# A gather kernel on one core: four gathers of 128 rows issued as eight of 64

## The chip, the cores and the metric

The kernel runs on one core of one Trainium2 chip. The metric is the device time of one execution in microseconds; the median of the runs counts. POOL is GpSimd, which issues the gathers here; SP is SyncE, DVE VectorE, ACT ScalarE, PE TensorE.

## What is computed

A recommendation model, batch 512. For each sample 26 fields of 32 numbers are looked up in 26 tables (`e`), two layers multiply fields pair by pair and weigh the products, and three dense layers follow. Cut to what matters:

```python
e = jnp.stack([tbl_0[ids[:, 0]], ..., tbl_25[ids[:, 25]]], axis=1)      # 512 x 26 x 32
x1 = einsum('bik,bjk,hij->bhk', e, e, W1) + b1
x2 = einsum('bik,bjk,hij->bhk', x1, e, W2) + b2
z = sum(concatenate([x1, x2], axis=1), axis=-1)                        # 512 x 256
h = maximum(concatenate([z, dense_ctx], axis=1) @ W_top1 + b_top1, 0)
h = maximum(h @ W_top2 + b_top2, 0)
y = h @ W_top3
```

## The kernel before, in words

The batch goes in four blocks of 128 samples, one sample to a partition. All engines have a program of their own and meet at semaphores. What follows is what bears on the change.

SP loads the indices of block 0 into `idx[:, 0, :]` (L266), then half of W2 (L267), W1 (L268), the indices of the other blocks (L269), `b1` (L271) and `dense_ctx` (L272); the weights of the dense layers come later (L274 to L281).

POOL gathers. One call of `gather` (L295) is one indirect DMA at L296: it takes 128 row numbers, one from each partition, and brings 128 rows of 128 bytes from the table of field f to `emb[:, f, :]`; when it has landed it adds 16 to the field's own semaphore `s_emb[f]`. Block 0 is 26 such calls in a row (L308), with the numbers straight from `idx`. The blocks after it are a loop (L310) whose body is two parts of 13 fields; each part waits until VectorE has copied its numbers to `idx_now` (`s_idx`, L302), which VectorE does when it has turned field 12 and field 25 of the block before (L466). So POOL issues 104 gathers one after another, in the order of the blocks and fields.

VectorE waits for each field (`turn`, L460) and transposes it into `embT` (L461); `multiply` (L473) makes the products of pairs in `pairs`, and `diag`, the other operand of the matmuls, is filled from `embT` by ScalarE (L345, blocks 0 and 1) or VectorE (L487; the last field directly from `emb`, L518, blocks 2 and 3). In block 0 VectorE also makes the matmul weights: after field 25 is turned and the last products are made, it waits for the 26 copies of F (`s_F`, L655), which ScalarE takes from TensorE's results at L353, and adds and copies them (`join_cross` and `join_own`, L553 to L595) before it turns the first field of block 1.

TensorE multiplies W1 and W2 into F (L714) while block 0 is gathered. For each block it then makes the sums over pairs (L729), weighs them (L749 to L768) and runs the dense layers (L794, L803, L811). The sums of a block start when all its fields are in `diag`.

Of the kernel before, what the change touches and what calls it, by code (L numbers as in the profile page):

```python
# [28 lines left out]
I32 = mybir.dt.int32  # L29
# [3 lines left out]
P = 128  # L33
# [9 lines left out]
def dlrm_tower(nc, dense, ids, tables, W_top1, b_top1, W_top2, b_top2, W_top3, W1, b1, W2, b2, out):  # L43
    BATCH, ND = dense.shape
    NF = ids.shape[1]
# [46 lines left out]
    def rows_of(s):  # L92

        ends = [row + end - first for _, first, end, slot, row in MOVES if slot == s]
        if N_OWN <= s < N_OWN + SHORT:
            ends = [ALONE + tri(SHORT)]
        return max(ends + [tri(OWN[s] + 1) if s < N_OWN else NP + 1])
# [19 lines left out]
    SPREAD_TO = [HALF, 19, 23, NF - 1]  # L117
    PACK_AT = [8, 11]

# [3 lines left out]
    with ExitStack() as ctx:  # L126
        def sb(name, shape, dt=F32):
            return ctx.enter_context(nc.sbuf_tensor(name, shape, dt))
# [4 lines left out]
        def sem(name):  # L133
            return ctx.enter_context(nc.semaphore(name))

        idx = sb("idx", [P, BLOCKS + 1, NF], I32)
        idx_now = sb("idx_now", [P, NF], I32)
        emb = sb("emb", [P, NF, K])
        embT = sb("embT", [P, ROWS, NF])
        diag = sb("diag", [P, ROWS, NF + 1, QUARTERS])  # L140
# [43 lines left out]

        s_ids = sem("s_ids")
        s_more_ids = sem("s_more_ids")
        s_w1 = sem("s_w1")
        s_w2 = sem("s_w2")
        s_dense = sem("s_dense")
# [4 lines left out]
        s_emb = [sem(f"s_emb{f}") for f in range(NF)]  # L194
# [69 lines left out]
        @block.sync  # L264
        def _(sp):
            sp.dma_start(idx[:, 0, :], ids[0:P, :]).then_inc(s_ids, 16)  # L266
            sp.dma_start(room_w[0:P // 2, 0:H * NF], W2.rearrange("h i l -> h (i l)")[0:P // 2, :]).then_inc(s_w2, 16)  # L267
            sp.dma_start(w1_nat[:, :, :], W1).then_inc(s_w1, 16)  # L268
            sp.dma_start(idx[:, 1:BLOCKS, :],  # L269
                         ids[P:BATCH, :].rearrange("(q p) f -> p q f", p=P)).then_inc(s_more_ids, 16)  # L270
            sp.dma_start(w1f[:, FW - 1:FW], b1.rearrange("(p o) -> p o", o=1)).then_inc(s_w1, 16)  # L271
            sp.dma_start(dense_nat[:, :, 0:ND], dense.rearrange("(q p) d -> p q d", p=P)).then_inc(s_dense, 16)  # L272
            sp.wait_ge(s_F_ps, 1)
            sp.dma_start(top1[:, :, :], W_top1[0:2 * P, :].rearrange("(c p) n -> p c n", p=P)).then_inc(s_top, 16)  # L274
            sp.dma_start(top1d[0:ND, :], W_top1[2 * P:2 * P + ND, :]).then_inc(s_top, 16)
            sp.dma_start(top1d[ND:ND + 1, :], b_top1.rearrange("(o n) -> o n", o=1)).then_inc(s_top, 16)
            sp.dma_start(top2[:, :, :], W_top2.rearrange("(c p) n -> p c n", p=P)).then_inc(s_top, 16)
            sp.dma_start(b2_sb[:, :], b2.rearrange("(p o) -> p o", o=1)).then_inc(s_top, 16)
            with nc.allow_non_contiguous_dma(reason="a few hundred words"):
                sp.dma_start(bt2[:, :], b_top2.rearrange("(c p) -> p c", p=P)).then_inc(s_top, 16)  # L280
                sp.dma_start(top3[:, :], W_top3.rearrange("(c p) o -> p (c o)", p=P)).then_inc(s_top, 16)  # L281
            with nc.sync.Fori(0, BLOCKS) as b:
                sp.wait_ge(s_y, b + 1)
                sp.dma_start(out[bass.ds(b * P, P), :].rearrange("p o -> o p"), y[:, :]).then_inc(s_out, 16)
            sp.wait_ge(s_out, 16 * BLOCKS)


        @block.gpsimd
        def _(pool):
            nc.gpsimd.memset(ident[:, :], 0.0).then_inc(s_ident0, 1)  # L290
            pool.wait_ge(s_ident0, 1)
            nc.gpsimd.affine_select(out=ident[:, :], in_=ident[:, :], compare_op=ALU.not_equal, fill=1.0, base=0,
                                    pattern=[[-1, P]], channel_multiplier=1).then_inc(s_ident, 1)

            def gather(f, rows):  # L295
                nc.gpsimd.indirect_dma_start(emb[:, f, :], None, tables[f],  # L296
                                             bass.IndirectOffsetOnAxis(ap=rows, axis=0)).then_inc(s_emb[f], 16)

            def gathers(b):
                for part in range(len(PARTS) - 1):  # L300

                    pool.wait_ge(s_idx, (b - 1) * (len(PARTS) - 1) + part + 1)  # L302
                    pool.sem_inc(s_room, 1)
                    for f in range(PARTS[part], PARTS[part + 1]):
                        gather(f, idx_now[:, f:f + 1])

            pool.wait_ge(s_ids, 16)
            for f in range(NF):  # L308
                gather(f, idx[:, 0, f:f + 1])
            with nc.gpsimd.Fori(1, BLOCKS) as b:  # L310
                gathers(b)

# [132 lines left out]
        def _(dve):  # L445
# [11 lines left out]

            def turn(b, f):

                dve.wait_ge(s_emb[f], 16 * (b + 1))  # L460
                nc.vector.transpose(embT[:, :, f], emb[:, f, :]).then_inc(s_turned, 1)  # L461
                if f + 1 in PARTS:

                    fields = slice(PARTS[PARTS.index(f + 1) - 1], f + 1)
                    ids_next = idx[:, bass.ds(b + 1, 1), fields].rearrange("p o f -> p (o f)")
                    nc.vector.tensor_copy(idx_now[:, fields], ids_next).then_inc(s_idx, 1)  # L466

            def multiply(b, f):

                c, j = divmod(f, HALF)  # L470
                f0 = HALF * c
                dve.wait_ge(s_turned, NF * b + f + 1)
                last = nc.vector.tensor_tensor(pairs[c][:, :, tri(j):tri(j + 1)], embT[:, :, f0:f + 1],  # L473
                                               embT[:, :, f:f + 1].to_broadcast([P, ROWS, j + 1]), ALU.mult)
                if j == HALF - 1:
                    last.then_inc(s_pairs, 1)

            def add_alone():

                nc.vector.tensor_copy(pairs[1][:, :, ALONE:ALONE + HALF], embT[:, :, 0:HALF])  # L480

            def spread(b, f0, f1):

                dve.wait_ge(s_turned, NF * b + f1)
                for q in range(QUARTERS):
                    quarter = slice(q * ROWS, (q + 1) * ROWS)
                    last = nc.vector.tensor_copy(diag[quarter, :, f0:f1, q], embT[quarter, :, f0:f1])  # L487
                return last

            def products(b, c, first=0, end=HALF):  # L490

                for j in range(first, end + (end == HALF)):
                    f = HALF * c + j
                    if j < HALF:
                        turn(b, f)
                    if j == 0 and c == 1:
                        add_alone()
                    elif j > 0:
                        multiply(b, f - 1)

            def start_block(b):

                dve.wait_ge(s_pairs, NCH * b)

            def start_pairs(b, c):

                dve.wait_ge(s_T_ps, NG * b - NG + GROUPS * (c + 1))

            def work_on(b):

                start_block(b)
                for f in range(NF + 1):
                    if f == NF - 1:

                        dve.wait_ge(s_emb[f], 16 * (b + 1))
                        for q in range(QUARTERS):
                            quarter = slice(q * ROWS, (q + 1) * ROWS)
                            last = nc.vector.transpose(diag[quarter, :, f, q], emb[quarter, f, :])  # L518
                        last.then_inc(s_diag, 1)
                    if f < NF:  # L520
                        turn(b, f)
                    if f == 0:
                        start_pairs(b, 0)
                    if f + 1 in SPREAD_TO:
                        n = SPREAD_TO.index(f + 1)
                        if n == 0:
                            dve.wait_ge(s_T_ps, NG * b)
                        spread(b, SPREAD_TO[n - 1] if n else 0, f + 1)
                    if f > 0:
                        multiply(b, f - 1)  # L530
                    if f == HALF:
                        start_pairs(b, 1)
                        add_alone()
                    if f in PACK_AT:
                        pack(dve, nc.vector.tensor_copy, b - 1, PACK_AT.index(f))
# [103 lines left out]
            f = HALF + EARLY  # L639
# [42 lines left out]
            with nc.vector.Fori(2, BLOCKS) as b:  # L682
                work_on(b)
# [194 lines left out]
```

## Time and profile before

| | |
|---|---|
| two runs | 180.65 and 180.95 us, median 180.8 us |
| the profiled execution: its span, first to last instruction | 181.5 us |
| mean granted TensorE clock | 0.906 |
| busy: PE, DVE, ACT, POOL | 142.8, 107.8, 93.5, 115.7 us |
| instructions of POOL | 110 |
| gathers, bytes each | 104, 16 KB |

The span comes from one profiled execution, the runs are others; of the profiled execution no other time than its span is given. In a row of the trace, a time is counted from the span's first instruction. DMA-issuing instructions of SP and ACT are listed for their queues (SPq) and don't count as busy; POOL's do.

### The profile page before, as it was taken

The page shows a single profiled execution, that of the slowest core. Times are in us where ns is not written, and L with a number is a line of the kernel's source. Part 1 is how long each engine was busy: PE and PEld are TensorE (multiplying, and loading weights), DVE is VectorE, ACT ScalarE, POOL GpSimd, SP SyncE. Part 2 cuts the span into 40 slices and gives each one's busy share as a digit, 9 for nine tenths or more (in the row PEclk, how much of TensorE's full clock was granted, in tenths as well). Part 3 has the DMA queues.
Part 4 walks back from the last instruction along what each step waited for, and adds up shares of the span by engine and source line. Part 5 has one row for each costly group of instructions (what it writes and reads, how often), then busy time and mean ns, then how long its engine had stood idle before and what let it go on. Part 6 is the DMA issues. An engine that isn't in the chain of part 4 may idle for free.

```text
span 181.5 us, 3340 instructions
## 1 busy us (share of the span) xinstructions
PE 142.8 (79%) x1103; PEld 131.1 (72%) x1103; DVE 107.8 (59%) x526; ACT 93.5 (52%) x191; POOL 115.7 (64%) x110
## 2 busy tenths in 40 slices
PE   0008999949999949149999999079999963999995
PEld 0006666439998949149999989079999953999993
DVE  2009979959995261529047999850689998041500
ACT  7934667985579996545566003014650220565013
POOL 4777777778898777779777777777777760000000
PEclk9999999995899997956999999656999995799999
DMA  6970630010000000000010001001010100000000
GB/s 144 211 145 11 190 76 14 13 18 9 9 4 7 11 14 14 16 11 7 11 18 11 14 11 18 13 14 14 11 18 11 20 11 4 0 0 0 0 0 0
DMA packets 6393, 5.11 MB, mean 28 GB/s; under 512 B 3670, under 2 KB 5850, under 8 KB 6251
## 3 DMA queue, kind: packets, MB, share of 16 engines
q0 software_dynamic: 3328, 1.71, 6.2%
q1 hardware_dynamic: 2970, 2.37, 5.7%
q10 hardware_dynamic: 80, 0.85, 2.1%
q8 instruction: 7, 0.11, 0.2%
q14 instruction: 8, 0.06, 0.1%
HBM read 4.93 MB, written 0.00 MB: 27 GB/s over the span
## 4 chain that ended last, share of the span: by engine, by line
POOL 43%; PE 23%; issue 17%; DVE 9%; DMA 6%; ACT 1%; POOLq 0%
POOL emb L296 43%; PE ring L729 16%; PE z_ps L749 4%; DVE diag L487 3%; DMA emb<-in_tbl,idx_now 3%; DMA emb<-in_tbl,idx 2%; DVE embT L461 1%; DVE pairs L473 1%; PE h_ps L794 1%; PE z_ps L803 1%; DMA idx<-in_ids 1%; DVE diag L518 1%; DVE across L253 1%; DVE room_t L260 1%; PE z_ps L768 0%
## 5 line engine op out<-in xcount | busy, mean ns | idle before, releaser
L296 POOL DMA_INDIRECT emb<-in_tbl,idx_now x78 | 89.2, 1144 | 23.8 <-issue 23.5
L729 PE MATMUL ring<-diag,pairs 128*96 128x108 f32 (+1 forms) x512 | 56.9, 279 | 10.9 <-DVE diag L518 9.9
L729 PEld LDWEIGHTS ring<-diag,pairs 128*96 128x96 f32 (+1 forms) x512 | 56.1, 189 | 11.9 <-issue 11.9
L461 DVE STREAM_TRANSPOSE embT<-emb 128x32 f32<-128x32 f32 x104 | 23.5, 235 | 48.5 <-DMA emb<-in_tbl,idx_now 18.0
L371 ACT COPY room_t<-ring 96x432 f32<-96x432 f32 (+1 forms) x64 | 32.9, 517 | 32.3 <-PE ring L729 32.2
L473 DVE TENSOR_TENSOR pairs<-embT 128x32 f32<-128x32 f32 (+12 forms) x104 | 36.1, 371 | 0.1
L749 PE MATMUL z_ps<-room_t,room_w 124*128 124x128 f32 (+7 forms) x256 | 32.2, 285 | 3.4 <-ACT room_w L404 2.5
L749 PEld LDWEIGHTS z_ps<-room_t,room_w 124*128 124x128 f32 (+7 forms) x256 | 31.0, 200 | 3.9 <-ACT room_w L404 2.7
L296 POOL DMA_INDIRECT emb<-in_tbl,idx x26 | 25.7, 989 | 8.9 <-issue 7.6
L714 PE MATMUL ring<-w1f,room_t 128*128 128x352 f32 x52 | 18.1, 490 | 0.3 <-ACT F L353 0.3
L345 ACT COPY diag<-embT 32x96 f32<-32x96 f32 (+2 forms) x28 | 14.3, 511 | 4.9 <-DVE embT L461 4.5
L794 PE MATMUL h_ps<-z,top 128*128 128x128 f32 x64 | 10.3, 311 | 6.3 <-ACT z L375 3.6
L487 DVE COPY diag<-embT 32x416 f32<-32x416 f32 (+3 forms) x36 | 13.9, 387 | 0.6
L794 PEld LDWEIGHTS h_ps<-z,top 128*128 128x128 f32 x64 | 9.0, 217 | 7.2 <-ACT z L375 3.8
L353 ACT COPY F<-ring 128x352 f32<-128x352 f32 x26 | 11.5, 460 | 5.0 <-PE ring L714 4.4
L714 PEld LDWEIGHTS ring<-w1f,room_t 128*128 128x128 f32 x52 | 9.8, 201 | 5.7 <-issue 1.5
L694 PE MATMUL h_ps<-ident,dense_nat 128*17 128x128 f32 x4 | 1.0, 409 | 14.1 <-DMA dense_nat<-in_dense_ctx 14.1
L694 PEld LDWEIGHTS h_ps<-ident,dense_nat 128*17 128x17 f32 x4 | 0.4, 129 | 14.2 <-issue 14.1
L260 DVE COPY room_t<-room_t 32x128 f32<-32x128 f32 (+3 forms) x36 | 8.7, 241 | 0.4
L803 PE MATMUL z_ps<-h,top 128*128 128x128 f32 x64 | 8.7, 295 | 0.0
L803 PEld LDWEIGHTS z_ps<-h,top 128*128 128x128 f32 x64 | 8.5, 214 | 0.0
L255 DVE COPY room_t<-room_t 28x896 f32<-28x896 f32 x6 | 3.7, 620 | 7.6 <-ACT room_t L371 7.4
(73 smaller groups left out, 124.5 us busy)
## 6 DMA issues: line engine op xcount, KB each, us to landing
emb<-in_tbl,idx_now POOLq DMA_INDIRECT x78, 2.4
top<-in_W_top SPq DMA_DIRECT2D x2, 512.0 KB
room_w<-in_L_rec_W ACTq DMA_DIRECT2D x1, 832.0 KB, 6.7
room_w<-in_L_rec_W SPq DMA_DIRECT2D x1, 832.0 KB, 10.4
emb<-in_tbl,idx POOLq DMA_INDIRECT x26, 2.6
w_nat<-in_L_rec_W SPq DMA_DIRECT2D x1, 338.0 KB, 11.2
out_y<-y SPq DMA_DIRECT2D x4, 0.5 KB
idx<-in_ids SPq DMA_DIRECT2D x1, 39.0 KB, 11.1
```

The source lines that it names most:

```text
L296: nc.gpsimd.indirect_dma_start(emb[:, f, :], None, tables[f], bass.IndirectOffsetOnAxis(ap=rows, axis=0)).then_inc(s_emb[f], 16)
L345: last = nc.scalar.copy(diag[quarter, :, f0:f1, q], embT[quarter, :, f0:f1])
L353: nc.scalar.copy(F[:, c, :], ring[c % RING][:, 0:FW]).then_inc(s_F, 1)
L371: nc.scalar.copy(dst, src).then_inc(s_T, 1)
L461: nc.vector.transpose(embT[:, :, f], emb[:, f, :]).then_inc(s_turned, 1)
L473: last = nc.vector.tensor_tensor(pairs[c][:, :, tri(j):tri(j + 1)], embT[:, :, f0:f + 1], embT[:, :, f:f + 1].to_broadcast([P, ROWS, j + 1 ...
L487: last = nc.vector.tensor_copy(diag[quarter, :, f0:f1, q], embT[quarter, :, f0:f1])
L714: nc.tensor.matmul(ring[c % RING][:, 0:FW], w2t[:, c, :], w1f[:, :], start=True, stop=True).then_inc(s_F_ps, 1)
L729: last = nc.tensor.matmul(ring[n % RING][0:ROWS_OF[c], i * WIDE:(i + 1) * WIDE], pairs[c][:, r, :], diag[:, r, :, :], start=True, stop=True)
L749: done = nc.tensor.matmul(z2_ps[:, 0:P], w12[rows, slot_of(c, s), :], T[c][rows, l_of(c, s), :], start=(first and i == 0), stop=(last and ...
L794: last = nc.tensor.matmul(h1_at(m), top1[:, part, m * P:(m + 1) * P], z[:, part, :], start=False, stop=(part == 1 and m % M1H == M1H - 1))
L803: last = nc.tensor.matmul(h2_at[m], top2[:, c, m * P:(m + 1) * P], h1[:, c, :], start=(c == 0), stop=(c == M1 - 1))
```

## The change

Block 0's gathers of fields 22 to 25 are each issued as two indirect DMAs of 64 rows: one for partitions 0 to 63, one for 64 to 127. The row numbers of the second come from a new tile, `idx_hi`, which holds those of samples 64 to 127 on partitions 0 to 63 and is loaded by SP as its second transfer. POOL waits for it before field 22. Each of the two adds 16 to `s_emb[f]`, so VectorE waits for 16 more in fields 22 to 25, in all blocks.

```diff
+    HALVED = 22
...
+        idx_hi = sb("idx_hi", [P // 2, NF], I32)
...
+        s_ids_hi = sem("s_ids_hi")
...
             sp.dma_start(idx[:, 0, :], ids[0:P, :]).then_inc(s_ids, 16)
+            sp.dma_start(idx_hi[:, :], ids[P // 2:P, :]).then_inc(s_ids_hi, 16)
...
             pool.wait_ge(s_ids, 16)
-            for f in range(NF):
+            for f in range(HALVED):
                 gather(f, idx[:, 0, f:f + 1])
+            pool.wait_ge(s_ids_hi, 16)
+            for f in range(HALVED, NF):
+                for first, rows in ((0, idx[0:P // 2, 0, f:f + 1]), (P // 2, idx_hi[:, f:f + 1])):
+                    nc.gpsimd.indirect_dma_start(emb[first:first + P // 2, f, :], None, tables[f],
+                                                 bass.IndirectOffsetOnAxis(ap=rows, axis=0)).then_inc(s_emb[f], 16)
             with nc.gpsimd.Fori(1, BLOCKS) as b:
                 gathers(b)
...
-                dve.wait_ge(s_emb[f], 16 * (b + 1))
+                dve.wait_ge(s_emb[f], 16 * (b + 1) + 16 * (f >= HALVED))
                 nc.vector.transpose(embT[:, :, f], emb[:, f, :]).then_inc(s_turned, 1)
...
-                        dve.wait_ge(s_emb[f], 16 * (b + 1))
+                        dve.wait_ge(s_emb[f], 16 * (b + 1) + 16 * (f >= HALVED))
```

## Rows read from the trace of the kernel before

**Rows 1.** The page, the chain that ended last: by engine, then by line.

```profile
POOL 43%; PE 23%; issue 17%; DVE 9%; DMA 6%; ACT 1%; POOLq 0%
POOL emb L296 43%; PE ring L729 16%; PE z_ps L749 4%; DVE diag L487 3%; DMA emb<-in_tbl,idx_now 3%; DMA emb<-in_tbl,idx 2%; DVE embT L461 1%; DVE pairs L473 1%; PE h_ps L794 1%; PE z_ps L803 1%; DMA idx<-in_ids 1%; DVE diag L518 1%; DVE across L253 1%; DVE room_t L260 1%; PE z_ps L768 0%
```

**Rows 2.** Line L296: count, ns min/median/max, starts; POOL's idle time before (us, times).

```profile
L296 POOL DMA_INDIRECT emb<-in_tbl,idx_now x78: 940/944/8818, 36.4 to 148.2; - x78
L296 POOL DMA_INDIRECT emb<-in_tbl,idx x26: 940/944/1197, 2.8 to 35.2; - x26
...
  issue: 31.1, 102
```

**Rows 3.** POOL in order of time: start, duration (us), instruction, idle before.

```profile
31.18 0.94 POOL L296 DMA_INDIRECT emb<-in_tbl,idx  x1 [0.30 <-issue]
32.43 1.19 POOL L296 DMA_INDIRECT emb<-in_tbl,idx  x1 [0.30 <-issue]
...
35.17 0.94 POOL L296 DMA_INDIRECT emb<-in_tbl,idx  x1 [0.30 <-issue]
36.42 0.94 POOL L296 DMA_INDIRECT emb<-in_tbl,idx_now  x1 [0.30 <-issue]
...
48.09 8.82 POOL L296 DMA_INDIRECT emb<-in_tbl,idx_now  x1 [0.30 <-issue]
57.21 0.94 POOL L296 DMA_INDIRECT emb<-in_tbl,idx_now  x1 [0.30 <-issue]
...
113.88 0.94 POOL L296 DMA_INDIRECT emb<-in_tbl,idx_now  x1 [0.30 <-issue]
...
148.18 0.94 POOL L296 DMA_INDIRECT emb<-in_tbl,idx_now  x1 [0.30 <-issue]
```

**Rows 4.** Busy time by engine in the stretch 36.4 to 57.2 us.

```profile
36.40:57.20 20.80, 18.08 (x155) 17.66 (x154) 18.31 (x113) 14.87 (x33) 18.36 (x8) 0.84 0.05 9
```

**Rows 5.** VectorE in order of time, block 0's last field to block 1's first.

```profile
39.42 0.24 DVE L461 STREAM_TRANSPOSE embT<-emb 128x32 f32<-128x32 f32 x1 [2.04 <-DMA emb<-in_tbl,idx]
...
40.56 1.53 DVE L581 TENSOR_TENSOR w12t<-F 128x13 f32<-128x13 f32 x10
...
55.65 0.43 DVE L571 COPY w12t<-own_w 128x55 f32<-128x55 f32 x3
```

**Rows 6.** Who waited for whom: us in total, times, longest us.

```profile
DVE embT L461 <- DMA emb<-in_tbl,idx_now: 18.0, 17, 1.9
```

**Rows 7.** VectorE in order of time, the ends of blocks 2 and 3.

```profile
113.73 0.24 DVE L461 STREAM_TRANSPOSE embT<-emb 128x32 f32<-128x32 f32 x1 [0.60 <-DMA emb<-in_tbl,idx_now]
...
116.25 0.24 DVE L461 STREAM_TRANSPOSE embT<-emb 128x32 f32<-128x32 f32 x1
...
118.09 0.94 DVE L518 STREAM_TRANSPOSE diag<-emb 32x32 f32<-32x32 f32 x4
...
151.35 0.94 DVE L518 STREAM_TRANSPOSE diag<-emb 32x32 f32<-32x32 f32 x4
```

**Rows 8.** TensorE in order of time: the sums of blocks 2 and 3.

```profile
119.27 15.25 PE L729 MATMUL ring<-diag,pairs 128*96 128x108 f32 x128 [5.65 <-DVE diag L518]
...
152.52 14.02 PE L729 MATMUL ring<-diag,pairs 128*96 128x108 f32 x128 [4.26 <-DVE diag L518]
```

**Rows 9.** SP's queue in order of time: start, us to issue, line.

```profile
3.73 2.26 SPq L272 DMA_DIRECT2D dense_nat<-in_dense_ctx  x1
...
19.28 0.33 SPq L276 DMA_DIRECT2D top1d<-in_b_top  x1
...
20.09 0.50 SPq L278 DMA_DIRECT2D b_sb<-in_L_rec_b  x1
```

**Rows 10.** Landing of the gathers at 33.92 and at 35.17 us, from their issue.

```profile
DMA to landing us min/median/max: 2.3/2.3/2.3
...
DMA to landing us min/median/max: 4.2/4.2/4.2
```

**Rows 11.** ScalarE in order of time: the last copy of F.

```profile
38.55 0.45 ACT L353 COPY F<-ring 128x352 f32<-128x352 f32 x1
```

## The prediction

> **What bounds the kernel now.** I read the chain that ended last, then the line that holds most of it, then that line's instructions in order of time on POOL, and last what the other engines do at the places where they meet it. In the chain, the reader is to see that POOL's gathers at L296 alone are 43% of the span and that a further 17% is "issue", most of it the gap between one gather and the next [rows 1]. The group of L296 shows 104 gathers: an undisturbed one takes 0.944 us, and POOL then stands 0.30 us before the next (31.1 us over 102 gaps) [rows 2]. In order of time the pitch is those two together, 1.244 us, from the first block without a pause into the second [rows 3]: POOL never waits for indices or room here, it waits for itself. The stream runs to 149 us. Two pauses in it are long: in the stretch 36.4 to 57.2 us POOL is busy for 18.36 us with eight gathers [rows 4], 10.8 us more than 8 x 0.944, and one gather of that stretch alone takes 8.82 us [rows 3]. It ends 0.83 us after VectorE's run of additions and copies from L581 to L571, which fills 40.56 to 56.08 us without a gap worth naming [rows 5].
>
> The other engines follow POOL. VectorE waited 17 times, 18.0 us together, for gathers that take their rows from idx_now [rows 6]. At the end of block 2 it waits 0.60 us for field 22, turns field 24 at 116.25 us, when it lands (113.88 issued, 2.4 us as for other gathers), and its last step before the matmuls, L518, ends at 119.03 us; TensorE starts on that block at 119.27 us [rows 7, 8]. After that POOL's lead is only small: the last gather starts at 148.18 us and lands about 2.4 us later, at 150.6 us, and L518 of block 3 starts at 151.35 us [rows 3, 7]. From 119.27 us on the chain runs through TensorE's block 2, VectorE's work behind it, and TensorE's block 3 at 152.52 us [rows 8]. So a shift of POOL's stream by some time moves 119.27 us by that time, and the end with it: nothing between has to give.
>
> **The change part by part.** (a) Four gathers of 128 rows go, eight of 64 rows come. Let x be the time of one of 64 rows. A field costs 2 (x + 0.30) in place of 1.244 us. No row of the trace has fewer than 128 rows on this queue, so x is bounded from both sides. Upper end: 0.944 us, the whole of a 128-row gather, since a half has no more to do; that adds 1.244 us a field, 4.98 us in all. Lower end: half of it, 0.472 us, since the two halves together still name 128 rows; that adds only the second gap, 0.30 us a field, 1.2 us in all. A gain is excluded on POOL for the same reason. The nearest row on what the count of rows does to an issue is SP's: the one-row load of L276 takes 0.33 us to issue, the 128-row load of L278 0.50 us [rows 9]. On a straight line 64 rows stand at 0.415, or 0.83 of 128 rows; applied to 0.944 that is x = 0.78 us. It is another engine's queue, so I use it as an estimate and place x halfway between 0.78 and 0.944, at 0.86 us: an instruction of this kind looks like mostly a fixed price. The sum: 4 x (2 x 1.16 - 1.244) = 4.3 us.
>
> No row here shows a shorter gather, so the trace can't say what part of 0.944 us is fixed. The Trainium skill, "DMA: Bandwidth & Descriptors", section "Anatomy of one DMA — SWDGE (gpsimd) path", calls the making of descriptors a small and variable part and says that many can be emitted before the added cost shows. By that, x would be 0.944 us, the sum 4.98 us and the time 185.8 us.
>
> (b) What the later gathers do to block 0. Field 22 starts at 31.18 us [rows 3]; seven pitches of 1.16 us on, and the 0.24 us by which the gather at 32.43 us was held up, the second half of field 25 starts at 39.5 us instead of field 25 at 35.17 us. Field 24 landed 2.3 us after its issue, field 25 4.2 us after [rows 10]. With 2.3 us the new landing is 41.8 us against 39.4 us, so VectorE's turn of field 25, and with it the additions that lock POOL out, come 2.4 us later; by then POOL has issued one or two gathers of block 1 fewer than before, 1.2 to 2.5 us that it has to make up behind the pause. Together 3.6 to 4.9 us, the 4.3 us of (a) again within the step of one gather. With the late landing of 4.2 us it is 4.3 us at once. The pause itself stays: its work on VectorE stands behind turn 25 in program order.
>
> (c) One small load more on SP, second in its queue, pushes five loads back by one issue, 0.50 us as L278's [rows 9]. It delays the weights, and so ScalarE's last copy of F, which ends at 39.00 us [rows 11]; the additions that need it start at 40.56 us now [rows 5] and about 43 us then, so it lies hidden. Without that cover it is worth 0.5 us. The new indices land within the first microseconds and are wanted at 31 us. The added wait on POOL is therefore no wait; behind it stand the eight halves and every later gather. The changed counts that VectorE waits for add no instruction.
>
> The profiled execution has a span of 181.5 us, and the median of the two runs, 180.8 us, is 0.7 us under that. The sum is 181.5 + 4.3 = 185.8 us as a span, and 185.1 us as a run.
>
> **The rivals.** First, not slower: a gather's time goes by its rows. Then x lies below 0.775 us, where 4 (2x + 0.60 - 1.244) falls under 3.6 us, 2% of 180.8 and about what a measurement of this kernel can tell from no change. The time is 182.0 us at x = 0.472, 184.4 us at the point itself, 183.2 us in the middle. For it: the instruction must name 128 addresses, and on SP the 512-row load of L272 takes 2.26 us to issue against 0.50 us for 128 rows [rows 9], so rows can cost. Against: 0.940 to 0.944 us in nearly all gathers tells nothing either way, and SP's 0.33 us for one row says that a large part is paid for any size.
>
> Second, dearer: each half costs a whole gather, field 25 lands late again, and POOL starts one gather more into the locked stretch, a further 1.24 us: 4.98 + 1.24 = 6.2 us, 187.0 us. For it: one gather has already fallen into that stretch and took 8.82 us [rows 3]. Against: the stretch moves with POOL.
>
> Third, partly absorbed: field 25 was 1.9 us later than field 24 in landing [rows 10]; if it now lands on time and the locked stretch, begun that much earlier, gives all of it back to POOL, 4.3 - 1.9 = 2.4 us are left, 183.2 us. Against: the gathers not issued before the stretch are issued behind it, one by one, while VectorE waits.
>
> Fourth, faster: none of the parts removes work from POOL; only x at its lower end together with a luckier meeting in the locked stretch, 1.2 - 1.24, comes to no change at all.
>
> **How the numbers follow.** The forecast, x from 0.78 to 0.944, has 0.57 and the time 185.1 us (184.5 to 185.8 us); the dearer case 0.04; rows 0.36; absorbed 0.02; faster by over 2% 0.01. Slower by over 2% is 0.57 + 0.04 = 0.61, within 2% 0.36 + 0.02 = 0.38, faster 0.01. The range goes down to 182.2 us, which leaves out only the last of the rows case, and up to 186.2 us, which leaves out the dearer case.
>
> **What would show it.** In the changed profile the eight halves stand between 31.2 and some 40.5 us on POOL with their own duration: 0.86 us, and a gap of 0.30 us; over 0.775 us the forecast's side, under it the first rival's. The first gather from idx_now moves from 36.42 us to 40.7 us, the gather after the long pause from 57.21 us to 61.5 us, TensorE's block 2 from 119.27 us to 123.6 us, block 3 from 152.52 us to 156.8 us. If the first moves and the later ones don't, the shift was absorbed and the chain was not what I read; if VectorE shows more waits of block 0 for F or for s_more_ids, the load on SP was not hidden.

## The result, and the profile after

The changed kernel took 187.47 us (two runs, 186.73 and 188.22), the kernel before 180.8 us: a ratio of 1.037, 95% interval 1.029 to 1.045. It is slower, as forecast, and above the range given (182.2 to 186.2 us). Timed again in six runs, beside 24 runs of the kernel before, it took 185.8 us against 181.66 us, 4.1 us more by the medians; the ratio is 1.026 (interval 1.019 to 1.033), which is some 4.7 us. A ratio with its interval is taken over runs in the faster of two states and a median over all runs, so the two need not agree. The profiled execution took 186.73 us and has a span of 184.9 us, so a run is 1.8 us longer than its span. For the kernel before that makes its profiled 181.5 us an execution of some 183.3 us, not one of the 180.8 us that the runs gave.

Line L318 of the kernel after, the eight halves: count, ns min/median/max, starts; what POOL's idle time before them was; the landing.

```profile
L318 POOL DMA_INDIRECT emb<-in_tbl,idx x4: 893/902/963, 31.3 to 38.8; - x4
L318 POOL DMA_INDIRECT emb<-in_tbl,idx_hi x4: 903/1056/1209, 32.5 to 40.1; - x4
...
  issue: 2.4, 8
...
DMA to landing us min/median/max: 2.2/2.4/3.3
```

A half takes 0.90 us where nothing disturbs it, against 0.944 us for a whole gather [rows 2], with the same gap of 0.30 us. So 64 rows more cost 0.04 us. (The Trainium skill agrees: "DMA: Bandwidth & Descriptors", section "Anatomy of one DMA — SWDGE (gpsimd) path", says that many descriptors can be emitted before the added cost shows.)

POOL of the kernel after in order of time: start, duration, instruction, idle before.

```profile
31.30 0.90 POOL L318 DMA_INDIRECT emb<-in_tbl,idx  x1 [0.30 <-issue]
32.51 1.21 POOL L318 DMA_INDIRECT emb<-in_tbl,idx_hi  x1 [0.30 <-issue]
...
40.11 1.21 POOL L318 DMA_INDIRECT emb<-in_tbl,idx_hi  x1 [0.30 <-issue]
41.62 0.95 POOL L301 DMA_INDIRECT emb<-in_tbl,idx_now  x1 [0.31 <-issue]
...
51.50 3.72 POOL L301 DMA_INDIRECT emb<-in_tbl,idx_now  x1 [0.31 <-issue]
55.52 1.02 POOL L301 DMA_INDIRECT emb<-in_tbl,idx_now  x1 [0.30 <-issue]
56.85 3.02 POOL L301 DMA_INDIRECT emb<-in_tbl,idx_now  x1 [0.30 <-issue]
60.18 0.94 POOL L301 DMA_INDIRECT emb<-in_tbl,idx_now  x1 [0.30 <-issue]
```

The reader is to see two things. The first gather of block 1 comes 5.2 us later than before, 41.62 against 36.42 us [rows 3]. But the long pause is another: where one gather stood 8.82 us before [rows 3], here one of 3.72 us ends at 55.22 us, one whole gather goes through, and the next stands 3.02 us. VectorE of the kernel after shows where the first was let in:

```profile
51.33 3.05 DVE L595 TENSOR_TENSOR w12t<-F 128x13 f32<-128x13 f32 x13
54.31 0.16 DVE L605 COPY w12t<-F 128x13 f32<-128x13 f32 x1
54.39 1.52 DVE L574 TENSOR_TENSOR own_w<-own_w,F 128x12 f32<-128x12 f32 x12
55.83 2.71 DVE L601 TENSOR_TENSOR w12t<-w12t,F 128x13 f32<-128x13 f32 x12
```

The additions of L595 (L585 before) end, one copy with a single operand follows, and 0.8 us after it the gather is done, though the additions of L574 are running by then. In the profile of before the same copy stood at the same place, at 50.86 us, and no gather got in:

```profile
47.91 3.04 DVE L585 TENSOR_TENSOR w12t<-F 128x13 f32<-128x13 f32 x13
50.86 0.19 DVE L595 COPY w12t<-F 128x13 f32<-128x13 f32 x1
50.94 1.53 DVE L564 TENSOR_TENSOR own_w<-own_w,F 128x12 f32<-128x12 f32 x12
52.38 2.72 DVE L591 TENSOR_TENSOR w12t<-w12t,F 128x13 f32<-128x13 f32 x12
```

The gain of one gather and more shows behind the pause: the tenth gather of block 1 starts at 60.18 us here, and in the profile of before at 58.46 us, so that of 5.2 us only 1.7 us are left. TensorE of the kernel after, the sums of blocks 2 and 3:

```profile
121.65 14.55 PE L739 MATMUL ring<-diag,pairs 128*96 128x108 f32 x128 [5.66 <-DVE diag L528]
...
155.00 14.93 PE L739 MATMUL ring<-diag,pairs 128*96 128x108 f32 x128 [5.06 <-DVE diag L528]
```

They start 2.4 and 2.5 us later than before [rows 8], though the runs are 4 to 7 us apart. The comparison of the two profiles alone is therefore misleading; the next section's first run says why.

### The profile page after: what moved, and what is told of

Same layout as the page of the kernel before. It is cut to its first block, busy times and chain, and to the rows that moved or that the text cites. A ratio compares the mean times of both kernels' runs of the same rounds, so it can differ in the third digit from the quotient of the medians.

```text
span 184.9 us, 3347 instructions
## 1 busy us (share of the span) xinstructions
PE 139.0 (75%) x1103; PEld 127.6 (69%) x1103; DVE 108.5 (59%) x526; ACT 93.5 (51%) x191; POOL 117.2 (63%) x114
## 3 DMA queue, kind: packets, MB, share of 16 engines
q1 hardware_dynamic: 3050, 2.38, 5.4%
## 4 chain that ended last, share of the span: by engine, by line
POOL 58%; issue 20%; PE 15%; DMA 4%; DVE 1%; POOLq 1%; ACT 0%
POOL emb L301 54%; PE ring L739 8%; POOL emb L318 4%; PE z_ps L759 4%; DMA emb<-in_tbl,idx_now 3%; PE h_ps L804 1%; PE z_ps L813 1%; DMA idx<-in_ids 1%; POOLq L128 1%; DVE diag L528 0%; DVE diag L497 0%; PE z_ps L778 0%; DVE embT L471 0%; PE z_ps L821 0%; ACT h L400 0%
## 5 line engine op out<-in xcount | busy, mean ns | idle before, releaser
L301 POOL DMA_INDIRECT emb<-in_tbl,idx_now x78 | 86.8, 1113 | 23.8 <-issue 23.8
L739 PE MATMUL ring<-diag,pairs 128*96 128x108 f32 (+1 forms) x512 | 55.9, 277 | 15.7 <-DVE diag L528 10.7
L739 PEld LDWEIGHTS ring<-diag,pairs 128*96 128x96 f32 (+1 forms) x512 | 55.1, 187 | 16.7 <-issue 16.7
L759 PE MATMUL z_ps<-room_t,room_w 124*128 124x128 f32 (+7 forms) x256 | 30.6, 276 | 3.4 <-ACT room_w L414 2.5
L759 PEld LDWEIGHTS z_ps<-room_t,room_w 124*128 124x128 f32 (+7 forms) x256 | 29.4, 191 | 4.0 <-ACT room_w L414 2.7
L301 POOL DMA_INDIRECT emb<-in_tbl,idx x22 | 21.8, 991 | 7.7 <-issue 6.4
L724 PE MATMUL ring<-w1f,room_t 128*128 128x352 f32 x52 | 16.9, 464 | 0.7 <-ACT F L363 0.7
L804 PE MATMUL h_ps<-z,top 128*128 128x128 f32 x64 | 10.8, 322 | 7.6 <-ACT z L385 5.7
L813 PE MATMUL z_ps<-h,top 128*128 128x128 f32 x64 | 8.0, 281 | 0.0
L813 PEld LDWEIGHTS z_ps<-h,top 128*128 128x128 f32 x64 | 7.8, 199 | 0.0
```

The costliest lines, as they stand in the source:

```text
L724: nc.tensor.matmul(ring[c % RING][:, 0:FW], w2t[:, c, :], w1f[:, :], start=True, stop=True).then_inc(s_F_ps, 1)
L739: last = nc.tensor.matmul(ring[n % RING][0:ROWS_OF[c], i * WIDE:(i + 1) * WIDE], pairs[c][:, r, :], diag[:, r, :, :], start=True, stop=True)
L759: done = nc.tensor.matmul(z2_ps[:, 0:P], w12[rows, slot_of(c, s), :], T[c][rows, l_of(c, s), :], start=(first and i == 0), stop=(last and ...
L804: last = nc.tensor.matmul(h1_at(m), top1[:, part, m * P:(m + 1) * P], z[:, part, :], start=False, stop=(part == 1 and m % M1H == M1H - 1))
L813: last = nc.tensor.matmul(h2_at[m], top2[:, c, m * P:(m + 1) * P], h1[:, c, :], start=(c == 0), stop=(c == M1 - 1))
```

## The experiments

Theory A: POOL's stream sets the end, a half costs nearly a whole gather, and what the stretch of VectorE's additions costs POOL differs from execution to execution. Its rivals: the price goes by rows; it comes from field 25's landing (rival B) or from the load on SP (rival C); or the halves cost something beyond POOL's count.

**The kernel before, a second time** (no edit).

> The kernel before, unchanged, profiled a second time. Theory A (the end follows POOL's stream, and what the locked stretch behind block 0 costs POOL differs from execution to execution): the time is 180.8 us again, but the profiled span lies near 179 us, 1.8 us under the run as in the changed kernel, and POOL loses some 8 us in the locked stretch in place of 10.8. Rival (the first profile is typical of the kernel): a span of 181.5 us and the 8.8 us gather again.

180.23 us in four runs (179.56 to 181.63); seven runs of the same kernel beside it went from 176.58 to 182.72 us. The profiled execution took 181.63 us, its span is 179.8 us. POOL in order of time:

```profile
46.31 3.71 POOL L296 DMA_INDIRECT emb<-in_tbl,idx_now  x1 [0.30 <-issue]
50.32 1.03 POOL L296 DMA_INDIRECT emb<-in_tbl,idx_now  x1 [0.30 <-issue]
51.66 2.81 POOL L296 DMA_INDIRECT emb<-in_tbl,idx_now  x1 [0.31 <-issue]
54.77 0.94 POOL L296 DMA_INDIRECT emb<-in_tbl,idx_now  x1 [0.30 <-issue]
```

The same kernel, and the pattern of the kernel after: 3.71, 1.03 and 2.81 us in place of one 8.82 us. Against this profile the change reads as it should: the tenth gather of block 1 goes from 54.77 to 60.18 us (5.4 us), the span from 179.8 to 184.9 us (5.1 us). Theory A holds in this pair; the first profile shows a worse execution. (The second profile of the kernel after, further down, gives another difference.) Busy time by engine in the stretch of the nine gathers (the fifth number pair is POOL's), here and in the kernel after:

```profile
35.90:54.70 18.80, 16.34 (x163) 15.83 (x162) 18.58 (x113) 15.83 (x36) 16.11 (x9) 1.00 0.07 11
```

```profile
41.60:60.10 18.50, 15.48 (x145) 15.51 (x146) 17.29 (x110) 12.68 (x28) 15.81 (x9) 0.83 0.06 9
```

POOL loses 16.11 - 9 x 0.944 = 7.6 us here, 7.3 us in the kernel after, and 10.8 us in the first profile of before [rows 4].

**Four whole gathers more, ahead of field 22.**

```diff
             for f in range(NF):
+                if f == 22:
+                    for n in range(22, NF):
+                        nc.gpsimd.indirect_dma_start(spare[:, n, :], None, tables[n], ...).then_inc(s_spare, 16)
                 gather(f, idx[:, 0, f:f + 1])
```

> The kernel before with four more whole gathers of 128 rows into a spare tile ahead of field 22 of block 0; nothing is split and SP loads nothing more. Theory A: POOL is lengthened by 4 x 1.244 = 4.98 us, so 185.8 us, and up to 187.5 us if the locked stretch is met worse, as in the changed kernel. Rival (the halves themselves cost, by their landings or the second tile of indices): clearly less than the changed kernel's 187.5 us, about 184 us.

185.59 us (184.83 to 187.09, four runs), 4.7 us over the 180.89 us of the seven runs of before (176.58 to 182.72 us). Within that spread four whole gathers cost what four fields in halves cost, which speaks for the count of gathers.

**The same four, behind field 25.**

```diff
             for f in range(NF):
                 gather(f, idx[:, 0, f:f + 1])
+            for n in range(22, NF):
+                nc.gpsimd.indirect_dma_start(spare[:, n, :], None, tables[n], ...).then_inc(s_spare, 16)
```

> The same four more gathers, but behind field 25 of block 0, so that block 0 lands when it did. Theory A (POOL's stream sets the end): 185.8 us as with the four ahead. Rival B (the late landing of field 25 sets it, by VectorE's additions and TensorE's block 0): 181 us, as before.

186.87 us (186.41 to 188.30), 6.0 us over before. VectorE turned field 25 where it did before (39.42 us [rows 5]), and its additions began at 40.43 us; the end moved all the same.

```profile
39.29 0.24 DVE L466 STREAM_TRANSPOSE embT<-emb 128x32 f32<-128x32 f32 x1 [1.81 <-DMA emb<-in_tbl,idx]
```

Rival B falls: field 25's landing is not what sets the end.

**The load alone.**

```diff
+            sp.dma_start(idx_hi[:, :], ids[P // 2:P, :]).then_inc(s_ids_hi, 16)
...
-            for f in range(NF):
+            for f in range(22):
+                gather(f, idx[:, 0, f:f + 1])
+            pool.wait_ge(s_ids_hi, 16)
+            for f in range(22, NF):
                 gather(f, idx[:, 0, f:f + 1])
```

> The changed kernel's load of idx_hi on SP and POOL's wait for it, but the gathers of fields 22 to 25 whole. Theory A: 180.8 us, the load is hidden. Rival C (the load ahead of the weights delays the first stages): 181.3 to 183 us.

182.62 us (181.12 to 183.17, four runs) against 180.89 us. That lies where rival C was expected, but also within the spread of before's own runs: by time alone inconclusive. Its profile has one gather of 8.33 us in the additions, the worse meeting again. For rival C to hold, the copies of F would have to come later. Here is the last one on ScalarE, with the load alone and then in the kernel after:

```profile
38.57 0.45 ACT L359 COPY F<-ring 128x352 f32<-128x352 f32 x1
```

```profile
37.95 0.45 ACT L363 COPY F<-ring 128x352 f32<-128x352 f32 x1
```

They end at 39.02 us and at 38.40 us, against 39.00 us before [rows 11]. The load did not delay the weights; a cost by another way is not excluded by these runs.

**The kernel after, a second time** (no edit).

> The changed kernel, unchanged, timed in more rounds. Theory A: POOL alone is longer by 8 x (0.90 + 0.30) - 4 x 1.244 = 4.65 us; the median over more runs comes to 185.5 us with runs from 183 to 188 us, since two runs of a kernel whose runs differ by some 4 us set the first one. Rival (a price beyond POOL's count, such as worse meeting in the locked stretch each time): 187.5 us again.

185.8 us (184.36 to 186.74, six runs), 4.1 us over the 181.66 us of before (24 runs, 178.35 to 185.45). Theory A's 185.5 us, not the rival's 187.5 us. The first two runs were high ones. The profiled execution took 184.43 us, and its span is 182.6 us: 2.8 us above the span of the second profile of before, where the first profile of the kernel after lay 5.1 us above it. So no single pair of profiles gives the price of the change.

**Half the rows.** Fields 22 to 25 of block 0 are gathered for samples 0 to 63 alone; the rows of the other 64 samples are left out.

```diff
-            for f in range(NF):
+            for f in range(22):
                 gather(f, idx[:, 0, f:f + 1])
+            for f in range(22, NF):
+                nc.gpsimd.indirect_dma_start(emb[0:P // 2, f, :], None, tables[f],
+                                             bass.IndirectOffsetOnAxis(ap=idx[0:P // 2, 0, f:f + 1], axis=0)).then_inc(s_emb[f], 16)
...
+            nc.vector.memset(emb[P // 2:P, 22:NF, :], 0.0)
```

> Fields 22 to 25 of block 0 are gathered for the first 64 samples alone, one gather each; the rows of samples 64 to 127 are left out (zeros). Theory A (the price is nearly fixed, 0.90 us for 64 rows): POOL gains 4 x 0.04 = 0.16 us, the time is 180.7 us. Rival (time goes by rows): 4 x 0.47 = 1.9 us less, 179 us, and 0.47 us a gather in the profile.

181.64 us in ten runs against 181.66 us: a ratio of 1.001, interval 0.996 to 1.005. Its gathers of 64 rows:

```profile
L311 POOL DMA_INDIRECT emb<-in_tbl,idx x4: 898/905/1029, 30.7 to 34.3; - x4
```

The price is nearly all fixed. The first rival of the prediction, time by rows, falls.

**VectorE's additions cut, before and after.** The same edit in both kernels; most of the additions are left out, so the weights are incomplete.

```diff
-                for j in range(first, end):
+                for j in range(first, 2 if (c, step) == (1, 1) else end):
...
-                for j in range(HALF):
+                for j in range(HALF if (c, step) == (0, 0) else 2):
```

> The kernel before with most of VectorE's additions between block 0 and block 1 left out (of the cross sums all but those of step 0 of chunk 0 keep 2 of 13 parts, and so does step 1 of the own sums of chunk 1), so that the weights are incomplete. Theory A (the additions lock POOL out, and how a gather meets them makes the runs differ): POOL's loss in block 1 falls from 8 to 11 us to about 3 us, the time to about 174 us, and the runs lie within 1.5 us. Rival (the differences come from elsewhere, such as the clock or the loads): the time falls by less than 3 us, or the runs stay 4 us apart.

> The changed kernel with the same additions left out. Theory A: 4.65 us over the kernel before with them left out, within 0.7 us. Rival (part of the change's cost is a worse meeting in the locked stretch): the distance falls to under 4 us. Rival (the halves have a price beyond POOL's count): over 5.5 us.

Before with the cut: 175.19 us (173.97 to 176.20), 6.5 us less than before by the medians, 0.969 (0.962 to 0.975) as a ratio. Its six runs lie 2.2 us apart, the twelve of the next kernel 2.9 us, the 24 of the full kernel 7.1 us. POOL in order of time, where the long pause was:

```profile
40.64 2.35 POOL L296 DMA_INDIRECT emb<-in_tbl,idx_now  x1 [0.30 <-issue]
43.30 0.94 POOL L296 DMA_INDIRECT emb<-in_tbl,idx_now  x1 [0.30 <-issue]
44.54 0.94 POOL L296 DMA_INDIRECT emb<-in_tbl,idx_now  x1 [0.30 <-issue]
```

The additions hold POOL. The time of 174 us was met within 1.2 us, the runs within 1.5 us of each other were not. That the spread of the runs comes from the additions is not shown: the six runs of the kernel after, with all its additions, lie 2.4 us apart, and eleven runs of the kernel before, beside the kernel with eight fields in halves, 3.0 us. After with the cut: 179.56 us (177.70 to 180.58, twelve runs), 4.4 us more than before with it (4.1 us without its two longest runs); forecast 4.65 us, within 0.7. So with the stretch nearly out of the way the change costs what POOL's count gives. A price beyond the count is not needed; a worse meeting, which was to show as less than 4 us, is not needed either, though a few tenths of one can't be excluded.

**Eight fields in halves.**

```diff
-    HALVED = 22
+    HALVED = 18
```

> The changed kernel with eight fields halved in place of four (fields 18 to 25): sixteen gathers of 64 rows. Theory A (each halved field costs POOL 2 x 1.20 - 1.244 = 1.16 us and POOL sets the end): 9.3 us over the kernel before, twice the four's 4.65 us; with the kernel before at 181 to 181.7 us that is 190 to 191 us. Rival (a step once, from field 25 landing later or from the locked stretch being met otherwise): about the changed kernel's 185.8 us, at most 187.5 us.

190.43 us (189.28 to 191.75) against 180.45 us: 10.0 us, 1.057 with an interval of 1.052 to 1.063; 9.3 us was expected. The cost is no step that comes once.

**Pauses for POOL.** The turns of block 1's fields 0 to 6 are moved into VectorE's additions, one at each of seven places (`{8: 0}` turns field 0 ahead of addition 8); in the second kernel a second transpose, of no use, stands behind each.

```diff
-    BLOCK_1 = [(range(HALF), range(9)), (range(HALF, 20), range(9, HALF)), (range(20, NF), [])]
+    BLOCK_1 = [(range(7, HALF), range(9)), (range(HALF, 20), range(9, HALF)), (range(20, NF), [])]
...
+            def let_in(f):
+
+                turn(1, f)
+                nc.vector.transpose(idle[:, f, :], zero[:, 0:1].to_broadcast([P, K]))    # second kernel only
...
-            join_cross(0, 1).then_inc(s_w12t, 1)
+            start_block(1)
+            dve.wait_ge(s_diag_act, NCUT[0])
+            join_cross(0, 1, {8: 0}).then_inc(s_w12t, 1)
...
-            join_cross(1, 0).then_inc(s_fold, 1)
+            join_cross(1, 0, {6: 1, 10: 2}).then_inc(s_fold, 1)
+            let_in(3)
...
+            let_in(4)
...
-            join_cross(1, 1)
+            join_cross(1, 1, {6: 5, 10: 6})
```

> The kernel before with the turns of block 1's fields 0 to 6, which read one operand, moved from behind VectorE's additions into them, one by one at seven places; the same work is done. Theory A (POOL is held while additions with two operands from SBUF follow each other without a pause, a gather that gets started between them goes through, and whether one does so by chance makes the runs differ): POOL's loss in block 1 falls from 9 to 11 us to some 4 to 6 us, the time to 176 to 178 us, and the runs lie closer. Rival (a pause of one turn is too short, or the whole stretch is locked): no change, 181 us.

> As the gaps before, but a second transpose with no use behind each of the seven turns, so that each pause is twice as long and VectorE has some 1 us more to do. Theory A: as good as the single gaps or up to 2 us better, if a single turn lets a gather in only by chance. Rival (single turns suffice): up to 1 us worse than those, as the stretch is longer.

Single turns: 178.79 us against 180.45 us, 0.990 (0.985 to 0.995), less than theory A hoped for; in its profile one gather still stood 3.66 us and gathers got in at some of the places only. Two transposes: 176.56 us (176.23 to 179.64), 0.980 (0.976 to 0.985). POOL of the second kernel in the same additions, whose profiled execution took 179.64 us, its slowest:

```profile
46.57 1.02 POOL L297 DMA_INDIRECT emb<-in_tbl,idx_now  x1 [0.30 <-issue]
47.90 1.61 POOL L297 DMA_INDIRECT emb<-in_tbl,idx_now  x1 [0.30 <-issue]
49.82 0.94 POOL L297 DMA_INDIRECT emb<-in_tbl,idx_now  x1 [0.30 <-issue]
51.07 0.99 POOL L297 DMA_INDIRECT emb<-in_tbl,idx_now  x1 [0.30 <-issue]
52.36 1.21 POOL L297 DMA_INDIRECT emb<-in_tbl,idx_now  x1 [0.31 <-issue]
53.88 1.02 POOL L297 DMA_INDIRECT emb<-in_tbl,idx_now  x1 [0.30 <-issue]
55.20 2.14 POOL L297 DMA_INDIRECT emb<-in_tbl,idx_now  x1 [0.31 <-issue]
```

Six of these seven start between 47.73 and 56.01 us, while the same three rows of additions run on as those in which one gather stood 8.82 us before. This kernel differs from the one with single turns by the useless transposes alone and is some 2 us faster, so it is the pauses that count, and not only that block 1's turns come earlier.

**The same among block 1's products.** Two transposes of no use ahead of four of the 13 products of the second half.

```diff
             for f in range(HALF, NF):
+                if f in (17, 20, 22, 24):
+                    for n in range(2):
+                        nc.vector.transpose(idle[:, 7 + (f - 17) + n, :], zero[:, 0:1].to_broadcast([P, K]))
                 multiply(1, f)
```

> The wide gaps, and four more pauses of two transposes with no use among the 13 products of block 1's second half, where POOL stands 3.0 to 4.0 us in one gather of block 2 in every profile so far. Theory A (the same hold, undone in the same way, and POOL still sets the end): POOL's loss in block 2 falls from 4 to some 1.5 us and the time by 2 to 3 us more, to 174 us. Rival (from there on VectorE's and TensorE's block 1 set the end, not POOL): the loss falls and the time stays at 176.5 us, or rises by up to 1 us for the longer stretch.

175.17 us (174.16 to 177.03) against 181.83 us, 0.974 (0.965 to 0.982): faster than both kernels. POOL in the products of the kernel with the first pauses alone, then here:

```profile
77.40 4.02 POOL L297 DMA_INDIRECT emb<-in_tbl,idx_now  x1 [0.30 <-issue]
```

```profile
76.54 0.94 POOL L297 DMA_INDIRECT emb<-in_tbl,idx_now  x1 [0.30 <-issue]
77.79 1.05 POOL L297 DMA_INDIRECT emb<-in_tbl,idx_now  x1 [0.30 <-issue]
79.14 1.15 POOL L297 DMA_INDIRECT emb<-in_tbl,idx_now  x1 [0.30 <-issue]
80.60 0.94 POOL L297 DMA_INDIRECT emb<-in_tbl,idx_now  x1 [0.30 <-issue]
```

The hold is gone, and the median is 1.4 us under the kernel with the first pauses alone, 2 to 3 us forecast. Each against the runs of the kernel before beside it, the gain is 6.7 us against 3.9 us by the medians, 4.7 us against 3.6 us by the ratios. How much of it is the second set's is not finer settled than that.

## Why the prediction missed

What bounds the kernel was read rightly: gathers added ahead of field 25 or behind it both move the end (4.7 and 6.0 us), and a double dose costs double (10.0 us). In all fourteen profiles the span ends 33.1 to 34.5 us behind the start of POOL's last gather, which itself lies between 139.5 and 154.9 us: the end follows POOL's stream.

Part (a) was right in kind, and a little small in one term: x is 0.90, not 0.86 us, so that POOL is longer by 8 x (0.90 + 0.30) - 4 x 1.244 = 4.62 us, not 4.3. The estimate from SP's loads pulled x down; a fixed price of another queue was no guide to this one's. Runs give 4.1 to 4.7 us (six against 24), 4.4 us with the additions cut. The 185.1 us of the forecast lies 0.7 us under the second measurement of 185.8 us.

Part (b) failed where it said that "the pause itself stays". The pause has two forms in one and the same kernel, one gather of 8.3 to 8.8 us or one of 3.7 us and another of 2.7 to 3.6 us, by whether a gather gets in at one copy between two rows of additions. The profile that the forecast rested on showed the worse form, and nothing in it said that there was another; the 18.36 us of [rows 4] were read as a property of the kernel. Of the two profiles alone, the change would seem to cost 3.4 us in the span, and of the signs named only the first ones came: the halves took 0.90 us and the first gather from idx_now started at 41.62 us, but TensorE's blocks 2 and 3 moved by 2.4 and 2.5 us, not by 4.3. This failure made the difference of the profiles smaller; it does not explain a time above the range.

The step that put the time outside is the range. It reached over the terms of the sum, x above all, and put the distance between runs of one kernel at nothing, without a reason. Two runs 0.3 us apart hid that; 24 runs of the kernel before lie over 7.1 us. A median of two runs of such a kernel can be off by a us or two without any cause in the change: 187.47 us in two runs, 185.8 us in six. The two forms of the pause are at most part of that: between the two profiles of before, one of either form, POOL's last gather differs by 2.2 us and the span by 1.7 us, and where the rest of 7.1 us comes from stays open. Why just those two were as high as they were can't be told: one has a profile, with the better form of the pause, the other has none.

Part (c) was right for the weights: F was not late. The step that sets the span against the run was wrong by 2.5 us (a run is 1.8 us longer than its span, not 0.7 us shorter); the forecast carried only a difference over, so it took no harm.

Of the rivals, rows fell by the half-rows kernel, and what spoke for them on SP was misread: in the second profile of the kernel after, the load of `b1`, ahead of that of `dense_ctx`, took 2.38 us to issue and `dense_ctx` 0.98 us, so the 2.26 us of L272 [rows 9] are no price of its rows. In the rest, the dearer case named 187.0 us, near the first measurement, but for a mechanism that the profile doesn't show: POOL lost less in the stretch, not more. The case that field 25's early landing gives time back did not occur: the second half of field 25 was turned 2.7 us after its issue, in place of 4.2 us, but the gathers behind it were all still to be issued, and the cost was 4.1 us or more, not 2.4.

## What to carry to other kernels

On a queue where 64 rows cost 0.90 us and 128 cost 0.944 us, count instructions, not rows, and never split a gather whose issuing engine sets the end. Before a small effect is forecast from one profile, look for waits in it that chance could have made, and give the range the spread of the runs. Where another engine's unbroken rows of instructions hold the issuing engine, a short pause at the right places is worth more than the work that it adds: 3.6 to 3.9 us for seven of them here.

## What was not expected of the hardware

VectorE's additions with two operands in SBUF hold a gather not for one instruction but as long as they follow each other: 13 of L585, 12 of L564 and 12 of L591 in a row, 8.82 us in one gather, though each of them takes 0.13 to 0.23 us on average. (The Trainium skill, "SBUF — State Buffer", sections "Who interferes with whom" and "Summary: rules for kernel authors", has it that where a VectorE instruction has two SBUF inputs and a GpSimd one reads SBUF, the second to issue is blocked until the first finishes; the traces agree that it is blocked, and show that the wait goes over from one instruction to the next.) The gather of 8.82 us ends 1.8 us behind the last of these additions, with ten copies (L567 to L571) in between; with the additions cut a gather beside the same copies took 0.94 us, so why it stood through them too is not known. A copy of 0.16 us between two rows of additions let a gather in in some executions and not in others; two transposes, some 0.25 us between the additions, let one in at most places. Once in, the gather needs some 0.8 us more, and those run beside the additions.
